# A transformer block on eight cores: experts loaded in column sections, sums of exponentials read from a row of ones, a shorter head, new step lists

**Profile.** The page is one execution under the profiler, slowest core; times in us unless marked ns, Lnnn a source line. Parts: engine busy times, 40 slices in busy tenths (PEclk is TensorE's granted clock), DMA queues, the critical chain, the costliest instruction groups (busy, mean ns, idle before and its releaser), DMA issues. The chain is left out here.

```text
span 131.9 us, 2908 instructions; the slowest of 8 cores (128.7 to 131.9 us)
## 1 busy us (share of the span) xinstructions
PE 118.5 (90%) x1012; PEld 100.7 (76%) x1012; DVE 76.4 (58%) x314; ACT 67.6 (51%) x199; POOL 33.9 (26%) x57
## 2 busy tenths in 40 slices
PE   7889999999999823999999999999999988998851
PEld 7878777777889611979999998999898866776430
DVE  5856597999988422261014215722831676879973
ACT  4055177899989602302000440013198587999850
POOL 8789930002600343000041000270000023024320
PEclk9999999999999995559999999999999999999998
DMA  4894797706799869269894000000000000000002
GB/s 117 160 334 157 177 217 182 203 23 140 155 250 145 303 149 332 89 138 302 167 323 167 0 5 2 0 2 0 5 0 0 0 0 5 0 5 5 0 0 80
DMA packets 8954, 14.31 MB, mean 109 GB/s; under 512 B 1804, under 2 KB 5132, under 8 KB 8940
## 3 DMA queue, kind: packets, MB, share of 16 engines
q1 hardware_dynamic: 8188, 12.23, 34.2%
q0 software_dynamic: 416, 1.45, 4.8%
q10 hardware_dynamic: 336, 0.45, 1.1%
HBM read 11.24 MB, written 2.87 MB: 107 GB/s over the span
## 5 line engine op out<-in xcount | busy, mean ns | idle before, releaser
L643 ACT ACTIVATE rel<-sm,mx 128x256 f32<-128x256 f32 (+1 forms) x48 | 24.4, 553 | 5.2 <-DVE mx L793 5.1
L793 DVE CUSTOM_DVE_ANT_0 sm<-PS,rel 128x256 f32<-128x256 f32 x32 | 17.9, 617 | 0.7 <-issue 0.7
L945 PE MATMUL PS<-w,w_mem 128*128 128x128 f32 x128 | 16.1, 282 | 0.0
L945 PE MATMUL PS<-rel,w_mem 128*128 128x128 f32 x128 | 15.6, 278 | 0.0
L945 PEld LDWEIGHTS PS<-w,w_mem 128*128 128x128 f32 x128 | 15.3, 196 | 0.2
L1076 PE MATMUL PS<-const_mem,rel 128*128 128x128 f32 x80 | 13.3, 296 | 2.4 <-issue 1.3
L492 POOL TENSOR_TENSOR rs<-rs,minus_half 128x1 f32<-128x1 f32 x10 | 5.9, 586 | 36.7 <-DVE rs L718 36.5
L945 PEld LDWEIGHTS PS<-rel,w_mem 128*128 128x128 f32 x128 | 14.9, 192 | 0.1
L586 ACT ACTIVATE wt<-PS 128x512 f32<-128x512 f32 (+1 forms) x21 | 11.5, 564 | 6.1 <-PE PS L1076 5.9
L1076 PEld LDWEIGHTS PS<-const_mem,rel 128*128 128x128 f32 x80 | 10.1, 166 | 4.4 <-issue 2.7
L793 DVE CUSTOM_DVE_ANT_0 sm<-PS,mask_add 128x256 f32<-128x256 f32 (+1 forms) x32 | 9.6, 353 | 5.5 <-issue 5.5
(11 more groups left out here) (177 smaller groups left out, 222.5 us busy)
## 6 DMA issues: line engine op xcount, KB each, us to landing
w_mem<-in_w SPq DMA_DIRECT2D x6, 512.0 KB, 6.3
w_mem<-in_w POOLq DMA_DIRECT2D x2, 512.0 KB, 12.4
wf_mem<-in_wf SPq DMA_DIRECT2D x1, 1024.0 KB, 13.8
band<-w_scr SPq DMA_DIRECT2D x4, 192.0 KB, 3.6
late_mem<-in_late SPq DMA_DIRECT2D x1, 768.0 KB, 14.5
rel<-e_scr SPq DMA_DIRECT2D x4, 158.0 KB, 3.8
w_scr<-w SPq DMA_DIRECT2D x8, 79.0 KB, 2.0
w_scr<-rel SPq DMA_DIRECT2D x8, 79.0 KB, 3.7
```

Of the source, the lines that this page charges most:

```text
L643: ins = A.activation(dst, sm[:, n % S_RING, i, 0:nk], ACT.Exp, bias=mx[:, a, h:h + 1], scale=-1.0, accum_out=sums[:, a, h:h + 1])
L793: ins = V.tensor_tensor_reduce(out=sm[:, n % S_RING, i, 0:nk], in0=bank(n % S_RING)[:, i * S:i * S + nk], in1=added, scale=1.0, scalar=3.0 ...
L945: ins = TE.matmul(dst, lhsT, rhs, start=i == 0, stop=i == len(pairs) - 1, **kw)
```

**Old kernel.**

- time, median of 3: 133.89 us
- profiled execution, its time: 133.69 us
- its span, slowest core (core 5): 131.9 us
- spans of the 8 cores: 128.7 to 131.9 us
- busy: PE, weight loads, DVE: 118.5, 100.7, 76.4 us
- busy: ACT, POOL: 67.6, 33.9 us
- mean granted TensorE clock, 8 cores: 0.957 to 0.970
- HBM read, written: 11.24 MB, 2.87 MB

**Reference program.**

```python
# per core: x, ctx are 256 x 256, 16 heads of 16, mask is all False
x = x + L0_xattn(layernorm(x), ctx, ctx)      # softmax(q k + q rel_k[clip(j-i)]) , then w v + w rel_v[clip(j-i)], @ Wo + bo
x = x + L0_ffn(layernorm(x))                  # 4 experts, one per token by argmax:
    # h = gelu(x @ W1[e] + b1[e])  (256 -> 1024);  y = layer_norm(h @ Wo + bo + x)
x = x + L1_xattn(layernorm(x), ctx, ctx, mask, causal)
x = x + L1_ffn(layernorm(x))                  # 8-bit activations times ternary weight
```

**Change tried.**

- W1 is laid out on the host in 4 column sections (256 columns of all experts each, contiguous per partition) and loaded in 8 pieces of 512 KB, all on SyncE's queue. "up" blocks 0 and 1 wait for section 0, blocks 2 and 3 for section 1, and so on. The last section lies where setup data was, so its load waits for their last readers.
- The first output weights and the first bias row (late, rows) leave GpSimd's queue for SyncE's, ahead of the sections. The b1 transfers come earlier; the mask is loaded last, and GpSimd makes the additive mask in a step of its own after tile 1's ffn_stats.
- In the first attention ScalarE no longer accumulates the sums of exponentials. A small product with a selection matrix (totals) reads them from the ones row of the weighing product; VectorE inverts and spreads them, TensorE transposes them (spread), ScalarE copies them.
- At the start: the identity is a transfer of its own, the query pack comes second, GpSimd takes the normalisation's powers before it copies the step blocks, the band's last column is a small product of its own, and the key product comes before the clip scores.
- The step lists of PE, DVE and ACT are new for all stages (PE's is shown); the filler step "heat 7" is gone.

```diff
--- before.py
+++ after.py
...
-PARTS_LOADED = (2, 4, 6, 8)
-EXPERTS_BY_POOL = PARTS_LOADED[0]
+SECTIONS, PIECES = 4, 2
+SECTION = E * C * I // SECTIONS
...
-    return n + n // RG
+    return n + max(0, n - T * PAIRS) // RG
+
+
+def inv_slot(n):
+
+    return wt_slot(RG * n + RG - 1) + 1
...
 PE_ORDER = steps("""
-    scores 0, keys0 1, scores 2, values0 0, scores 4, probs_T 0, probs_T 1, scores 6, keys1 0, scores 8, values1 0, probs_T 2, probs_T 3, scores 10,
-    inverse 0, probs_T 4, heat 7, probs_T 5, probs_T 6, weigh 0, probs_T 7, scores 13, band_T 0, inverse 1, probs_T 8, weigh 1, probs_T 9, probs_T 10,
-    rel_v 0, probs_T 11, out0 0, weigh 2, inverse 2, probs_T 12, probs_T 13, ffn_in 0, router 0, probs_T 14, probs_T 15, experts 0, weigh 3, inverse 3,
-    up 0, band_T 1, up 1, up 2, rel_v 1, up 3, out0 1, up 4, up 5, ffn_in 1, up 6, up 7, router 1, down 0, experts 1, down 1, up 8, up 9, up 10, l1_in 0,
-    up 11, l1_q 0, up 12, scores 16, up 13, up 14, up 15, probs_T 16, scores 19, down 2, down 3, probs_T 17, probs_T 18, probs_T 19, inverse 4,
-    scores 22, weigh 4, probs_T 20, l1_in 1, l1_q 1, probs_T 21, probs_T 22, scores 24, scores 25, probs_T 23, scores 27, inverse 5, probs_T 24, weigh 5,
-    scores 29, probs_T 25, probs_T 26, probs_T 27, out1 0, inverse 6, probs_T 28, weigh 6, probs_T 29, probs_T 30, probs_T 31, inverse 7, weigh 7,
-    out1 1, bit_T 0, bit 0, bit_T 1, bit 1
+    scores 0, keys0 1, scores 2, values0 0, probs_T 0, scores 4, probs_T 1, probs_T 2, keys1 0, scores 7, scores 9, probs_T 3, values1 0, scores 10,
+    scores 12, probs_T 4, probs_T 5, weigh 0, probs_T 6, probs_T 7, scores 13, weigh 1, band_T 0, probs_T 8, probs_T 9, totals 0, rel_v 0, spread 0,
+    probs_T 10, probs_T 11, out0 0, weigh 2, probs_T 12, ffn_in 0, probs_T 13, router 0, probs_T 14, probs_T 15, experts 0, weigh 3, up 0, band_T 1,
+    totals 1, up 1, rel_v 1, spread 1, up 2, out0 1, up 3, up 4, up 5, ffn_in 1, up 6, up 7, router 1, down 0, experts 1, down 1, up 8, up 9, up 10,
+    l1_in 0, up 11, l1_q 0, up 12, scores 16, up 13, up 14, scores 19, up 15, probs_T 16, down 2, down 3, probs_T 17, probs_T 18, probs_T 19, scores 22,
+    weigh 4, inverse 4, probs_T 20, l1_in 1, l1_q 1, probs_T 21, probs_T 22, scores 24, probs_T 23, inverse 5, scores 27, weigh 5, scores 29, probs_T 24,
+    probs_T 25, probs_T 26, probs_T 27, out1 0, inverse 6, probs_T 28, weigh 6, probs_T 29, probs_T 30, probs_T 31, inverse 7, weigh 7, out1 1, bit_T 0,
+    bit 0, bit_T 1, bit 1
 """)
...
 POOL_ORDER = steps("""
-    ffn_stats 0, gelu 0, ffn_stats 1, ffn_out 0, l1_stats 0, l1_in 0, gelu 2, ffn_out 1, l1_stats 1, l1_in 1, scores 26, x3_stats 0, x3_stats 1
+    ffn_stats 0, gelu 0, ffn_stats 1, mask 0, ffn_out 0, l1_stats 0, l1_in 0, gelu 2, ffn_out 1, l1_stats 1, l1_in 1, scores 26, x3_stats 0, x3_stats 1
 """)
...
-        def load_expert(engine, e, half):
-            at = slice(half * I // 2, (half + 1) * I // 2)
-            signal = w1_started if half == 0 and e < EXPERTS_BY_POOL else w1_loaded[half]
-            engine.dma_start(w1[:, e, :, at], w1_in[e][:, at].rearrange("(c p) i -> p c i", p=P)).then_inc(signal, 16)
-
-
         @block.sync
         def _(sp):
             def load_pack(n):
                 sp.dma_start(pack_at[n], packs[n]).then_inc(pack_loaded[n], 16)
             sp.dma_start(X[:, 0, :], tile(x, 0)).then_inc(x_loaded[0], 16)
-            sp.dma_start(const_mem[:, :], consts).then_inc(const_loaded, 16)
-            for n in ("q", "c", "k"):
+            sp.dma_start(ident, consts[:, 0:P]).then_inc(ident_loaded, 16)
+            load_pack("q")
+            sp.dma_start(const_mem[:, P:], consts[:, P:]).then_inc(const_loaded, 16)
+            for n in ("c", "k"):
...
             load_pack("v")
+            sp.wait_ge(b1_zeroed, 1)
+            for i in range(PARTS):
+                sp.wait_ge(b1_split, 2 * i + 1)
+                sp.dma_start(b1_parts[ROWS * i:ROWS * i + E, :], b1_cut[:, i, :]).then_inc(b1_ready, 16)
             sp.wait_ge(zeros_made, 3)
-            sp.wait_ge(rel1_zeroed, 1)
...
-            def load_experts(slot):
-                for section in range(PARTS_LOADED[slot], PARTS_LOADED[slot + 1]):
-                    load_expert(sp, section % E, section // E)
+            def load_experts(section, piece):
+                at, n = section * SECTION, SECTION // PIECES
+                sp.dma_start(w1_mem[:, at + piece * n:at + (piece + 1) * n], w1_in[section][:, piece * n:(piece + 1) * n]).then_inc(w1_loaded[section], 16)
             write_probs(0)
+            read_band(0)
             write_probs(1)
-            read_band(0)
             read_band(1)
+            sp.dma_start(late_mem[:, 0:LATE_FIRST], late[:, 0:LATE_FIRST]).then_inc(late_loaded[0], 16)
+            sp.dma_start(rows[:, 0, :], rows_in[0:D].partition_broadcast(P)).then_inc(rows_loaded[0], 16)
+            for section in range(2):
+                for piece in range(PIECES):
+                    load_experts(section, piece)
+            write_probs(2)
+            load_experts(2, 0)
+            read_band(2)
+            load_experts(2, 1)
+            write_probs(3)
             for half in range(2):
                 sp.wait_ge(k0_ready[half], 1)
             sp.wait_ge(q0_ready, 2)
             sp.wait_ge(pool_consts, 2)
-            load_experts(0)
-            for m in range(T):
-                sp.dma_start(mask_u8[:, m, :], tile(mask, m)).then_inc(mask_loaded, 16)
...
-            sp.wait_ge(b1_zeroed, 1)
-            for i in range(PARTS):
-                sp.wait_ge(b1_split, 2 * i + 1)
-                sp.dma_start(b1_parts[ROWS * i:ROWS * i + E, :], b1_cut[:, i, :]).then_inc(b1_ready, 16)
-            write_probs(2)
-            load_experts(1)
-            read_band(2)
-            write_probs(3)
...
             read_band(3)
-            load_experts(2)
+            load_experts(3, 1)
             sp.dma_start(rows[:, 1:, :].rearrange("p r d -> p (r d)"), rows_in[D:].partition_broadcast(P)).then_inc(rows_loaded[1], 16)
             sp.wait_ge(v0_psum, 1)
             sp.wait_ge(k1_psum, 1)
             sp.wait_ge(v1_psum, 1)
             sp.dma_start(wf, wf_in.rearrange("(i p) d -> p i d", p=P)).then_inc(wf_loaded, 16)
             sp.dma_start(late_mem[:, LATE_FIRST:], late[:, LATE_FIRST:]).then_inc(late_loaded[1], 16)
+            for m in range(T):
+                sp.dma_start(mask_u8[:, m, :], tile(mask, m)).then_inc(mask_loaded, 16)
             for u in range(T):
                 sp.wait_ge(out_ready, u + 1)
                 sp.dma_start(tile(out, u), N2[:, u, :]).then_inc(stored, 16)
...
             Gp.memset(wk0_mem, 0.0).then_inc(wk0_zeroed, 1)
             Gp.memset(w0[:, :, S:, :], 0.0).then_inc(w0_zeroed, 1)
             Gp.memset(rel0[:, 0, :, :], 0.0).then_inc(zeros_made, 1)
-            pool.wait_ge(const_loaded, 16)
-            Gp.tensor_copy(step_mem[:, :].rearrange("p (m i) -> p m i", i=R), step_blocks.unsqueeze(2).broadcast_to([P, BLOCKS + 1, R])).then_inc(steps_spread, 1)
             pool.wait_ge(ones_made, 3)
             for u in range(T):
                 deviation(u)
-            pool.wait_ge(xn_ready, T)
+            pool.wait_ge(const_loaded, 16)
+            Gp.tensor_copy(step_mem[:, :].rearrange("p (m i) -> p m i", i=R), step_blocks.unsqueeze(2).broadcast_to([P, BLOCKS + 1, R])).then_inc(steps_spread, 1)
...
                     pool.wait_ge(b1_split, 2 * i + 1)
                     Gp.tensor_tensor(b1_sb[:, :], b1_sb[:, :], b1_cut[:, i, :], ALU.subtract).then_inc(b1_split, 1)
                     pool.wait_ge(b1_split, 2 * i + 2)
-            for written in w_written[:C]:
-                pool.wait_ge(written, 16 * RG)
-            pool.dma_start(late_mem[:, 0:LATE_FIRST], late[:, 0:LATE_FIRST]).then_inc(late_loaded[0], 16)
-            pool.dma_start(rows[:, 0, :], rows_in[0:D].partition_broadcast(P)).then_inc(rows_loaded[0], 16)
-            for e in range(EXPERTS_BY_POOL):
-                load_expert(pool, e, 0)
             pool.wait_ge(rows_loaded[0], 16)
             pool.wait_ge(xn_ready, T)
             pool.wait_ge(tail_masked, 1)
             Gp.tensor_tensor(XB[:, :, :], X[:, :, :], rows[:, BO0:BO0 + 1, :].broadcast_to([P, T, D]), ALU.add).then_inc(xb_ready, 1)
-            pool.wait_ge(mask_loaded, 16 * T)
-            Gp.tensor_scalar(mask_add[:, :, :], mask_u8[:, :, :], MASKED, None, ALU.mult).then_inc(pool_order, 1)
-            pool.wait_ge(pool_order, 1)
-            for u in range(T):
-                Gp.affine_select(out=mask_add[:, u, :], in_=mask_add[:, u, :], compare_op=ALU.is_ge, fill=MASKED,
-                                 base=TILE[u] * P, pattern=[[-1, S]], channel_multiplier=1).then_inc(mask_ready, 1)
 
 
             def add_row(dst, src, row, t):
...
                     add_row(XG, X1, BETA, t).then_inc(xg_ready, 1)
                     pool.wait_ge(fnT_psum, t + 1)
                     add_row(FB, FN, BF_, t).then_inc(fb_ready, 1)
```

(145 more changed lines are left out.)

12 lines of the change are left out of this document (6 added, 6 removed).

**After the run.** Change in run time: +5.2%.

The changed kernel takes 139.87 us (median of 4, 139.38 to 141.43) against 133.38 us for the kernel before on the same chip: a ratio of 1.0524, 95% interval 1.0429 to 1.062. Ratios here leave out executions in which one die (cores 0 to 3, or 4 to 7) lagged by over 1% at a lower clock, or which took over 1.5% more than the fastest of the same kernel; medians are of all executions. The profiled execution took 139.87 us, with spans of 135.1 to 138.0 us by core, where before they were 128.7 to 131.9.

The account below looks back on a forecast made before the run. One serial chain, not engine throughput, was taken to bound the kernel between first attention and "up 0". Gains of 3.6 + 1.3 + 3 + 0.5 + 0.5 - 0.8 = 8.1 us, less 0.5 for late sections, gave 126.3 us, range 122.5 to 130.

Parts of the forecast that it names:

- the mask was the hold-up ahead of "up 0": Before tile 0's "up 0": moving GpSimd's mask work behind the normalisation's power removes about 3.6 us of VectorE idle time.
- the bias row was a second one: Before "up 0": with the bias row loaded earlier, its 1.27 us addition no longer precedes the output product's, gaining 1.3 us.
- The step that failed: Between first attention and "up 0": all the gain is on the path, as "up 0" starts in a full TensorE stream.
- the clock would give back 3 us: In 53 to 62 us: without the idle time TensorE's clock stays at 1.00 instead of 0.65, giving 3 us.
- The new order of the transfers: At the "up" blocks: expert sections arriving after an earlier "up" may give back up to 1 us; 0.5 taken.
- the way to the other side: At "up", reached 8 us earlier: TensorE stalls on sections 2 and 3, clock halves, second attention loses a little; about 133.5 us.
- Head, sums and lists: Shorter head gains 0.5 us, ScalarE's dropped accumulator reads 0.5; the sums' new serial chain ahead of out0 costs 0.8.

**Why the prediction was wrong.**

**The main cause of the slowdown.** Tile 1's band is the diagonal strip of its exponentials, which goes out to memory and comes back skewed, by a write, a read, a write and a read in series on SyncE's queue. With 0.5 to 2 MB of expert weights put before each of the four (in the kernel before 1 MB before each of the first two and none before the others), the band came back later (61.2 us instead of 58.8 on the slowest profiled cores), while TensorE, whose step list has the band's transposes right behind "up 0", reached them 7 us earlier. It waited 8.1 us, and the idle time cost it the clock: 0.50 until about 69.9 us, of which it worked 8 us. With the band's transfers moved ahead of the second half of the expert weights, the ratio to the kernel before went from 1.0524 to 1.0117, and with the transposes also three up blocks later to 0.9903.

**That the mask was the hold-up ahead of "up 0": right. That the bias row was a second one, worth 1.3 us: too much.** 3.6 us for the mask, 1.3 us for the bias row and some of the clock were forecast; "up 0" moved from 58.46 to 51.65 us, that is 6.8 us. But with the mask alone moved in the kernel before, it started at 51.84 us on the slowest core. There, and on one more core, the late bias row still held VectorE up by about 0.9 us; on the other six it cost 0.1 us at most. So most of the 6.8 us came from the mask and the half clock that went with its wait.

**The step that failed: that all of this gain is on the path to the end, because "up 0" starts in a full TensorE stream.** A full stream up to "up 0" says nothing about what follows. One step behind it in the list stood tile 1's band, and in the kernel before VectorE could start on it only at 58.79 us, after 0.98 us idle for it, 0.3 us behind the start of "up 0". It needs about 0.5 us more before the transposes can start (61.24 to 61.74 in the changed kernel), so about 59.3 us against the 60.67 measured: had the band landed no sooner, the start of the transposes could have moved by only 1.4 us. (On core 7 of the kernel before, band ready at 58.43 us and transposes at 58.92, by nothing.) The kernel before with the mask alone moved shows both sides. Where the band was ready at 57.4 to 58.0 us, TensorE waited 4.6 to 5.3 us for it, and these cores ended at 131.1 to 132.4 us, no earlier than before; where it was ready by 54.0, they ended at 125.3 to 125.9. The slowest core sets the time, and the median was 133.95 against 132.71 us.

**That the clock would give back 3 us: it gave nothing.** The idle stretch before "up 0" went and took its half clock with it (about 7.5 us of work on the profiled core), but a longer idle stretch arose behind "up 0", with 8.2 us of work at half clock after it. With that wait filled by 16 unused products the clock stayed at 1.00 and the ratio fell from 1.0524 (1.0429 to 1.062) to 1.0225 (1.0143 to 1.0307), 4.0 us; the time from the transposes to the first down product, which the landing of the band does not touch, fell by 3.3 to 4.3 us. The Trainium skill, page "TensorE: Matmul & The Clock Gate", section "HAM oscillation — how this bites in real kernels", puts the cost of a half-clock stretch at the stretch times 1 - 1.2/2.4. By that, an estimate, 8.2 us of work between 61.7 and 69.9 us cost 4.1 us, and the run agrees.

**The new order of the transfers, set at 0.5 us: the wrong transfer was priced.** I looked for an expert section that comes late. In the changed kernel none did; late was the small traffic, 316 KB out and 192 KB back, twice in series, between the pieces. The same holds for the way to the other side that was named, in which TensorE stalls on the later expert sections at half clock and the time is 133.5 us: the kind of thing was right, but it stalled on the band, for 8.1 us, and the time was 139.87 us.

**Head, sums and lists (0.5 + 0.5 - 0.8 us, a small gain): nothing up to the output product, and a loss of 1.0 us behind it.** The first scores start at 14.40 us (before 14.29), and tile 0's output product at 42.87 (before 42.86). So the accumulator reads taken off ScalarE (its busy time in 14 to 44 us fell from 25.2 to 22.5 us) bought no time there. From the start of the band's transposes to the first down product the kernel before takes 17.6 us; with the new lists and sums, and the clock kept at 1.00 by the unused products, it takes 18.6 to 18.7. From the first down product on, the second attention included, both take 53.5 to 53.8 us. The new sums and lists are thus 1.0 us of the slowdown and not its main cause. Nor did the rest of the change buy anything beyond the mask: with the band's transfers moved alone, undisturbed cores ended at 125.2 us, and in the kernel before with the mask alone moved at 125.3.

**What stays open.** Why the same transfers land 3 to 4 us apart on the cores of one execution was not tried; it decides which core is the slowest. What it did that two of the expert pieces left GpSimd's queue for SyncE's was not run by itself. Nor was the order of the transfers in the kernel before.

**What to carry to other kernels.**

Before a wait is counted as a gain, walk the engine's list on past it: for the next few steps, find when each of their other inputs is ready. The gain ends at the first step whose input is not, unless that input comes sooner too. Small transfers that depend on each other in series (write, read back, write, read back) need their place in a queue ahead of bulk loads: here one link took 9.3 us behind 2 MB of weights and 3.4 us with none in front. Look at when the last link is issued, and how long it then takes to land. And on eight cores read the row on all of them: in two of the kernels here half or more of the cores had the whole gain, and the time did not show it.

**What the runs showed that was not expected.**

- A clock lost to idle time made up over half of the loss: of the 7.0 us by which the changed kernel is slower (5.24%), 4.0 us went when TensorE was merely kept busy with unused products during its wait.
- A small difference in a landing time can be doubled. With the band's transfers moved, a band ready at 52.5 us gave a span of 125.2 us and one at 55.7 us a span of 131.2: 3.2 us became 6.0, as the wait of 3.4 us was followed by about 6 us of work at a granted clock of 0.50.
- Landing times scatter in groups. With the mask alone moved, tile 1's band was ready at 53.6 to 54.0 us on four cores and at 57.4 to 58.0 us on the other four, with the same program. The four late ones were the even-numbered cores, so of each two neighbours (0 and 1, 2 and 3, and so on) one was late and one was not; in another execution it was the odd-numbered one in three of the four pairs (spans of 125.2 to 126.6 us against 132.0 to 134.3). Why was not tried, but a single core's trace would have shown either the whole gain or none of it.
